# Walking the three bf16 parts of a split value by value instead of field by field

### Which function is being tuned?

```python
e = jnp.stack([tbl_0[ids[:, 0]], ..., tbl_31[ids[:, 31]]], axis=1)      # 512 x 32 x 16
x0 = xk = e
for W in (W0, W1, W2):                                                  # each gives 64 rows
    xk = jax.nn.relu(jnp.einsum('bmd,bhd,mhk->bkd', x0, xk, W))
    outs.append(jnp.sum(xk, axis=2))
h = jnp.concatenate([jnp.concatenate(outs, axis=1), dense_ctx], axis=1)
h = jnp.maximum(h @ W_top1 + b_top1, 0.0)
h = jnp.maximum(h @ W_top2 + b_top2, 0.0)
y = h @ W_top3
```

### What was edited?

The writes of parts 0, 1 and 2 now go through `parts` in the order in which it lies (value outside, fields inside), and it is `rows` (or `rows_first`) that is read across: neighbouring elements of the walk are 16 f32 apart. The subtraction between them that makes the rest in place keeps its order, with fields outside and values inside. The same values are computed, by as many instructions of the same sizes.

```diff
         def first_part(k, p, h, js):
 
-            return parts[p * K:(p + 1) * K, :, k, h * M // 2 + js.start:h * M // 2 + js.stop]\
-                .rearrange("p d j -> p j d")
+            return parts[p * K:(p + 1) * K, :, k, h * M // 2 + js.start:h * M // 2 + js.stop]
+
+        def rest_first(p, h, js):
+
+            return rows_first[p * K:(p + 1) * K, h, js, :].rearrange("p j d -> p d j")
...
             def part0(lo=0, hi=M):
-                act.activation(parts[:, :, 0, lo:hi].rearrange("p d m -> p m d"), rows[:, lo:hi, :],
+                act.activation(parts[:, :, 0, lo:hi], rows[:, lo:hi, :].rearrange("p m d -> p d m"),
                                ACT.Copy).then_inc(part0_done, 1)
 
             def part1(lo=0, hi=M):
-                act.activation(parts[:, :, 1, lo:hi].rearrange("p d m -> p m d"), rows[:, lo:hi, :],
+                act.activation(parts[:, :, 1, lo:hi], rows[:, lo:hi, :].rearrange("p m d -> p d m"),
                                ACT.Copy).then_inc(part1_done, 1)
...
                     for h in range(2):
-                        last = act.activation(first_part(k, p, h, js), rows_first[mine, h, js, :], ACT.Copy)
+                        last = act.activation(first_part(k, p, h, js), rest_first(p, h, js), ACT.Copy)
...
-                return dve.tensor_tensor(parts[:, :, 2, lo:hi].rearrange("p d m -> p m d"), rows[:, lo:hi, :],
-                                         parts[:, :, 1, lo:hi].rearrange("p d m -> p m d"), ALU.subtract)
+                return dve.tensor_tensor(parts[:, :, 2, lo:hi], rows[:, lo:hi, :].rearrange("p m d -> p d m"),
+                                         parts[:, :, 1, lo:hi], ALU.subtract)
...
                         last = dve.tensor_tensor(rows_first[mine, h, js, :], rows_first[mine, h, js, :],
-                                                 first_part(0, p, h, js), ALU.subtract)
+                                                 first_part(0, p, h, js).rearrange("p d j -> p j d"), ALU.subtract)
...
                     for h in range(2):
-                        last = dve.tensor_tensor(first_part(2, p, h, js), rows_first[mine, h, js, :],
+                        last = dve.tensor_tensor(first_part(2, p, h, js), rest_first(p, h, js),
                                                  first_part(1, p, h, js), ALU.subtract)
```

### Where does the old version spend its time?

One profiled execution on the slowest core, in us unless ns is written; L12 is line 12 of the kernel. 1 busy time (PEld: TensorE's weight loads), 2 busy tenths in 40 slices (PEclk: granted clock), 3 DMA queues, 4 the chain that ended last, 5 costly groups with the idle time before them and its releaser, 6 DMA issues.

```text
span 415.5 us, 4847 instructions
## 1 busy us (share of the span) xinstructions
PE 329.6 (79%) x1436; PEld 103.4 (25%) x1444; DVE 309.4 (74%) x263; ACT 161.7 (39%) x220; POOL 265.9 (64%) x194
## 2 busy tenths in 40 slices
PE   0034557977489989969599979695999999899997
PEld 0031102221132222313132322231332322222242
DVE  2531339669284899978989769899998897999910
ACT  0135551461342544336253353472614636241022
POOL 2777778748848887896377888876580332857600
PEclk9999955999979999989799999999899999999999
DMA  9406999988149999950099999910799998002000
GB/s 168 65 6 176 267 292 235 248 231 226 34 138 291 276 277 251 270 143 26 14 295 290 268 251 243 265 44 0 218 292 301 293 298 214 2 2 73 3 2 0
DMA packets 25370, 72.59 MB, mean 175 GB/s; under 512 B 13028, under 2 KB 16872, under 8 KB 17096
## 3 DMA queue, kind: packets, MB, share of 16 engines
q1 hardware_dynamic: 13192, 68.02, 60.2%
q10 hardware_dynamic: 8064, 3.29, 4.0%
q0 software_dynamic: 4096, 1.06, 2.3%
HBM read 71.29 MB, written 1.05 MB: 174 GB/s over the span
## 4 chain that ended last, share of the span: by engine, by line
PE 33%; POOL 20%; issue 13%; DMA 12%; DVE 11%; ACT 7%; SPq 2%; ACTq 1%; DVEq 0%; POOLq 0%
PE acc L727 27%; POOL rows L315 10%; DMA x0b<-x_dram 10%; DVE z_v L651 8%; POOL z_g L330 6%; POOL z_g L341 4%; ACT parts L381 2%; ACT parts L377 2%; DVE features L591 2%; PE q_ps L822 2%; ACT x_pool L434 2%; SPq L250 1%; PE x_ps L702 1%; DVE rows L574 1%; DMA z_g<-base_first 1%
## 5 line engine op out<-in xcount | busy, mean ns | idle before, releaser
L651 DVE TENSOR_TENSOR z_v<-x_ps,x0b 128x1024 f32<-128x1024 f32 x197 | 228.3, 1216 | 14.4 <-PE acc L727 11.1
L727 PE MATMUL acc<-z_v,w_sb 128*64 128x512 f32 x808 | 204.0, 624 | 34.3 <-DVE z_v L651 26.2
L330 POOL TENSOR_TENSOR z_g<-x_pool,x0b 128x1024 f32<-128x1024 f32 x59 | 140.1, 2390 | 82.4 <-PE acc L727 48.7
L315 POOL DMA_INDIRECT rows<-table,ids_sb x96 | 92.4, 963 | 29.4 <-issue 25.4
L727 PEld LDWEIGHTS acc<-z_v,w_sb 128*64 128x64 f32 x808 | 56.0, 141 | 161.7 <-issue 94.5
L727 PE MATMUL acc<-z_g,w_sb 128*64 128x512 f32 x236 | 63.9, 624 | 13.6 <-POOL z_g L330 13.5
L434 ACT ACTIVATE x_ps<-acc 64x512 f32<-64x512 f32 x58 | 33.1, 570 | 64.7 <-PE acc L727 64.2
L341 POOL DMA_INDIRECT z_g<-table,ids_first x32 | 32.7, 1021 | 16.5 <-issue 9.4
L434 ACT ACTIVATE x_pool<-acc 64x512 f32<-64x512 f32 x64 | 37.9, 592 | 1.8 <-DVE x_ps L621 0.9
L423 ACT ACTIVATE z_a<-x_ps 128x1024 f32<-128x1024 f32 x21 | 21.5, 1025 | 42.0 <-PE acc L727 27.1
L727 PE MATMUL acc<-z_a,w_sb 128*64 128x512 f32 x140 | 36.4, 607 | 0.0
(11 more groups left out here) (61 smaller groups left out, 123.5 us busy)
## 6 DMA issues: line engine op xcount, KB each, us to landing
x0b<-x_dram SPq DMA_DIRECT2D x64, 512.0 KB, 9.3
x0b<-x_dram SPq DMA_DIRECT2D x128, 256.0 KB, 10.0
rows<-table,ids_sb POOLq DMA_INDIRECT x96
w_sb<-w ACTq DMA_DIRECT2D x8, 128.0 KB, 5.1
x_dram<-x_t ACTq DMA_DIRECT2D x6, 128.0 KB, 1.8
z_g<-table,ids_first POOLq DMA_INDIRECT x32, 3.2
x0b<-w_top SPq DMA_DIRECT2D x1, 512.0 KB, 3.9
x0b<-w ACTq DMA_DIRECT2D x1, 256.0 KB, 4.5
```

The lines of the kernel that those rows point to most:

```text
L315: pool.indirect_dma_start(rows[:, f, :], None, table, bass.IndirectOffsetOnAxis(ids_sb[:, f:f + 1], 0)).then_inc(gathered, 16)
L330: pool.tensor_tensor(z_g[:, k % RING_G, :], x_pool[:, p, :], x0b[:, p, t, :], ALU.mult).then_inc(z_g_made, 1)
L651: dve.tensor_tensor(z_v[:, k % RING_V, :], x_ps[:, p, :], x0b[:, p, t, :], ALU.mult).then_inc(z_v_made, 1)
L727: last = pe.matmul(acc[grp * K:(grp + 1) * K, p, :], w, z[:, grp * GRP:(grp + 1) * GRP], start=start, stop=stop)
```

### What were the times without the change?

| | |
|---|---|
| median of 3 runs | 418.86 us (417.96 to 420.73) |
| profiled execution | 417.26 us |
| its span in the trace | 415.5 us |
| TensorE matmul busy | 329.6 us (79%) |
| VectorE busy | 309.4 us (74%) |
| ScalarE busy | 161.7 us (39%) |
| GpSimd busy | 265.9 us (64%) |

### What was predicted before the run?

VectorE's in-order queue was taken as the bound where the split runs. Savings of 2.5 us in each of two splits, about 3 and perhaps 2.5 us sum to 10.5, less 1.5 us for waits: 410.0 us, range 404.5 to 415.5.

### Faster or slower?

New time over old: 0.958, so faster.

The kernel takes 401.94 us in the median (400.68 to 403.90, 4 runs) beside 419.80 us before (417.96 to 421.15, 4 runs); the ratio is 0.958 with a 95% interval from 0.952 to 0.964. The profiled execution took 401.44 us beside 417.26 us, so the traces show 15.8 of the 17.9 us between the medians.

What follows compares the result with a forecast made beforehand.

Steps and rivals of the forecast that it cites:

- the scattered bf16 write: In the split's parts 0, 1 and 2: most of the cost put on this write, about 4.9 ns an element.
- The rival: In the split: f32 read across costs as much as the scattered write, nothing saved, about 420 us; chance of within 1% 0.16.
- the new durations of parts 0 and 1: On ScalarE in the split: about 1.0 us expected for 512 elements, from about 2,503 ns.
- part 2, VectorE's last subtraction: On VectorE in the split: 1.1 to 1.9 us expected, from up to 4,272 ns.
- what the second and third chunks' splits would keep: Some 2.5 us saved in each, with part 2 shorter and the TensorE gap of 4.56 us nearly closed.
- the small split in the first chunk: At 58.91 us: perhaps 2.5 us kept of 4 us given up, as first loads of x0 follow close behind.
- the first chunk's full split with the stretch to the next: About 3 us saved: part 0 earlier by 1.5 us, the later steps by as much again.
- the start-up ahead of the first tile: Savings ahead of the first tile counted as nothing, since those tiles wait for their loads.
- The 1.5 us taken off for later waits: Taken from the 10.5 us sum, for waits that turn to GpSimd's products.
- The unchanged subtraction: Between the split's parts, writing f32 in order: 1,027 to 1,886 ns, expected to stay as it is.

### Why was the prediction right in direction and too small?

The forecast was 410.0 us with a range from 404.5 to 415.5 us; the kernel takes 401.94 us, below that range. The direction was right and the saving was 17.9 us instead of about 9.

**The main cause.** Writing the bf16 parts in the order in which they lie makes each instruction of the split less than half as long: run behind the kernel's last work, with GpSimd idle, ScalarE's two parts (parts 0 and 1) take 1.08 instead of 2.47 us and VectorE's third (part 2) 1.02 instead of 2.44 us. Inside the kernel the third fell further, from 4.27 to 1.00 us in the second chunk's split, because it also stopped waiting for a GpSimd product. VectorE's queue is in order, and products that TensorE needs stand behind the split in it: TensorE's idle gap there fell from 4.56 to 0.98 us, and its granted clock over the 5 us behind the gap rose from 0.53 to 1.00. Of the 15.8 us between the two traces 4.6 arise ahead of the first chunk's full split, 1.7 in it, and 5.4 and 4.3 in the second and third chunks' splits; the stretches between add 0.8 and take back 0.9. With ScalarE's two parts changed alone the kernel took 406.2 us (ratio 0.964, 0.957 to 0.972), with VectorE's part changed alone 413.6 us (0.982, 0.975 to 0.990), beside 419.4 us, so ScalarE's parts are the larger share.

**Right: the scattered bf16 write is what cost.** The prediction read this from 4.9 ns an element where bf16 is written across, against 2.0 ns where it is only read across. Instructions of the same size run one after the other on each engine at the end of the kernel, with GpSimd idle, show it directly: on ScalarE 2.47 us for a bf16 write across, 1.07 us for an f32 write across at the same step, 1.08 us for the new walk; on VectorE 2.44 us for the third part in the old walk, 1.05 us with f32 output, 1.02 us in the new walk. The rival, that an f32 read across would cost as much as the scattered write did, is out by the same numbers. The Trainium skill, in "SBUF — State Buffer", section "Specifications (TRN2)", says that each access that crosses to a new 16-byte line pays a penalty. ScalarE agrees, with 0.63 us in order and 1.06 to 1.08 us with f32 across. The larger part of the old cost, from 1.07 to 2.47 us at the same step, comes with the two-byte write; why is not shown.

**Right: the new durations of parts 0 and 1** (1.0 us expected, 1.09 and 1.11 measured), and slightly high for part 2, VectorE's last subtraction (1.1 to 1.9 expected, 1.00 measured).

**Wrong: what the second and third chunks' splits would keep**, put at "some 2.5 us in each" for a shorter part 2 and a TensorE gap that nearly closes. The lead of the changed kernel grows by 5.4 us across the second chunk's split and by 4.3 us across the third's. Two things were missed.

- *The 4.27 us of part 2 were not all its walk.* Old part 2 takes 2.44 us when GpSimd is idle. In the kernel before, it came up 0.37 us after the start of a GpSimd product (199.05 and 198.68 us) and ended 2.3 us after the end of that. These are GpSimd's product and the unchanged subtraction ahead of old part 2, the product beside old part 2, and the product behind the new one:

```profile
193.19 2.36 POOL L330 TENSOR_TENSOR z_g<-x_pool,x0b 128x1024 f32<-128x1024 f32 x1 [0.20 <-PE acc L727]
194.61 1.86 DVE L574 TENSOR_TENSOR rows<-rows,parts 128x512 f32<-128x512 f32 x1 [0.69 <-ACT parts L377]
...
198.68 2.35 POOL L330 TENSOR_TENSOR z_g<-x_pool,x0b 128x1024 f32<-128x1024 f32 x1
...
191.74 3.16 POOL L333 TENSOR_TENSOR z_g<-x_pool,x0b 128x1024 f32<-128x1024 f32 x1
```

  VectorE's subtractions with two inputs in SBUF and GpSimd's products exclude each other here. The subtraction with the unchanged walk, which makes the rest in place ahead of part 1, takes 1.05 us where no product is in its way (in the third split with VectorE's part alone changed). In the second chunk it takes 1.86 us before and 2.71 us after, and ends 0.92 us after GpSimd's product in both (195.55 to 196.47 and 188.60 to 189.52 us); in all three splits of both kernels that figure is 0.88 to 0.93 us. The products that VectorE makes from PSUM take 1.2 us beside GpSimd's all the time. The Trainium skill has this in "SBUF — State Buffer", section "SBUF: two separate sides": VectorE and GpSimd share a port pair by an exclusive lock, a VectorE operation with two SBUF inputs needs it against a GpSimd operation that reads SBUF, and who starts first holds it for the whole instruction; the trace agrees, with the numbers above.

  In the changed kernel part 2 came up 0.03 us ahead of the next GpSimd product and not 0.37 us behind it, as it no longer waits 0.32 us for part 1. So it went first, 1.00 us long, and the GpSimd product waited, 3.16 us long instead of about 2.4. That this order, and not the walk alone, made a large part of the gain is shown by moving part 2 back: a memset of 0.43 us ahead of it in these two splits made part 2 take 2.58 us, TensorE's gap 3.15 us and the kernel 408.6 us, some 6 us more than the changed kernel. In its trace, that of the longest of its four executions, the two splits are only 1.7 and 0.2 us shorter than before, though the walk is the new one. The prediction had no step for this order, and nobody planned it, so that much of the gain is luck. It repeats, though: part 2 is 0.01 to 0.03 us ahead of the product in both splits of the changed kernel, of the one with ScalarE's parts alone changed and of the one with the full splits alone changed.
- *The clock behind the gap.* In the 5 us behind the old gap of 4.56 us the granted clock averaged 0.53, against 1.00 behind the new one of 0.98 us. The prediction counted the gap and not this. With only the old gap filled with matmuls whose results nothing uses, the clock stayed at 1.00, the second chunk's split took 1.9 us less, and the kernel 1.8 us less (ratio 0.9951, 0.9916 to 0.9985). These 1.9 us and the 3.6 us by which the gap shrank make up the 5.4 us of the second split, to 0.1 us.

**Wrong: the small split in the first chunk**, put at 2.5 of 4 us since loads of x0 follow close behind. The loads were not that close: the lead was 0.4 us ahead of that split, 4.2 us behind it, 5.5 us some 20 us later and 4.6 us at the first gathered chunk, where 0.9 us went to a wait for the gathered rows. With all three small steps put back to the old walk the kernel took 408.2 us, some 6 us more than the changed kernel.

**About right:** the first chunk's full split with the stretch to the next (3 expected, 2.5 seen), and the start-up ahead of the first tile, which gives next to nothing: at the third tile of the first phase the lead is 0.4 us, in an execution in which the first gathers had landed 0.7 us earlier. The 1.5 us taken off for later waits were 0.9 us, and not for GpSimd's products as the prediction had it: between the second and the third split TensorE now waits 1.4 us for gathered rows.

The unchanged subtraction, expected to stay as it is, grew by 0.85 us in the median. In the second chunk it comes up earlier inside the same GpSimd product and ends as long after it as before, so what was 0.69 us of idle time ahead of it became a part of its duration; from ScalarE's copy of `x_t` ahead of the split up to its end it took 6.3 us both before and after (190.22 to 196.47 and 183.18 to 189.52 us).

What is not settled: how the small steps' 6 us divide between VectorE's time and the clock (0.86 instead of 0.69 between 60 and 80 us) was not run by itself.

### What carries over to other kernels?

When a two-byte output must be reordered, write it in the order in which it lies and read the four-byte input across; on both engines this cost less than half of the reverse. A VectorE instruction with two SBUF inputs that is longer than its twins may be waiting for GpSimd's instruction: compare its end with the end of that, and see which of the two comes first before counting its time as work. Count an idle gap of TensorE together with the clock behind it, and check on which side of a neighbour's instruction the shortened one will come up, since here a delay of half a microsecond in two places cost some 6 us.

### What did the runs show of the hardware?

- Writing 512 bf16 per partition across took 2.4 to 2.5 us on ScalarE at steps of 64 and of 256 bytes, and 512 f32 across 1.07 us at 256 bytes: the width of the element made the difference, and between these two steps there was none.
- On VectorE a subtraction that writes bf16 across took 2.44 us and a copy that does so 1.31 us; with f32 output they took 1.05 and 0.60 us. Reading bf16 across beside f32 in order cost nothing over the new walk (1.05 and 1.02 us).
- VectorE's subtraction of two SBUF tiles and GpSimd's product held each other up for whole instructions, either way: the unchanged subtraction grew from 1.05 to as much as 3.1 us, and two products in a row from about 4.7 (twice 2.36) to 7.0 us. The wait shows in the profile as a longer instruction, not as idle time before it.
- Over the 5 us behind an idle gap TensorE's granted clock averaged 0.66 (gap of 2.32 us, ScalarE's parts alone), 0.50 and 0.71 (3.15 us, VectorE's part alone and part 2 moved) and 0.53 (4.56 us, the kernel before), against 1.00 behind a gap of 0.98 us and where the old gap was filled with matmuls.
